# Second layer of a two-layer transformer kernel: one batch normalised earlier, two buffers doubled, the token mix moved to VectorE for six of eight batches, the last batch finished in two halves

### What is the reference?

```python
sa, ca, ga, sb, cb, gb = ...                              # six rows per batch
h = layernorm(x) * (1 + ca) + sa
# attention inside windows of 64 tokens, 16 heads of 8 channels
qkv = h @ W_qkv
q, k = _layernorm(q, ln_gamma, ln_beta), _layernorm(k, ln_gamma, ln_beta)   # over the 8 channels of a head
attn = softmax(q @ k^T)                                  # SCALE is 1
x = x + ga * ((attn @ v) @ W_proj + b_proj)
h = layernorm(x) * (1 + cb) + sb
# channel mix: each token with the token before it
xr = mu_r * h + (1 - mu_r) * h_prev
xk = mu_k * h + (1 - mu_k) * h_prev
x = x + gb * (sigmoid(xr @ W_r.T) * (square(relu(xk @ W_k.T)) @ W_v.T))
```

### What does the change do?

- Batch 2 gets its residual, its norm statistics and its normalisation in slots -16 to -14, with the first two batches; before, in slots -8 to -5. Its later steps, and those of batch 3, come one to two slots earlier. Its key and query transposes move from slots 11 and 12 to 9 and 10.
- The head variances and roots have two buffers each, so that one batch's root no longer waits for the batch before.
- For batches 0 to 5 the mix is made ahead of the product: ScalarE multiplies GT by mu (two 128x512 copies), VectorE adds the shifted GT times 1 - mu (two 128x512 operations), and TensorE then does one product for the key path and four for the gate path, where it did two and eight. Batches 6 and 7 keep the mix on TensorE. GT has two buffers.
- The steps of batch 6 behind its softmax are put into slots of their own. The last batch does everything behind its softmax in two halves of two tiles each (A, B), with its normalisation and its last addition on VectorE in place of GpSimd, and two stores.

The core of the diff:

```diff
@@ -1672,32 +1672,63 @@
 STEP1 = {"acc": (-3, 0), "stats": (-3, 2), "xn": (-3, 3), "hT": (-3, 6), "qk0": (-3, 7), "qk1": (-2, 0), "qk2": (-2, 1),
          "qk3": (-2, 2), "bias": (-2, 1), "rq0": (-2, 3), "newton": (-2, 4), "qkn": (-2, 7), "kT": (-1, 1), "qT": (-1, 2),
          "n0": (0, 5), "n1": (0, 7), "n2": (1, 1), "n3": (1, 3), "yT": (1, 4), "pj": (1, 6), "xn2": (1, 7),
-         "gT": (2, 3), "ck": (2, 4), "ka2": (2, 5), "cr": (2, 5), "kv": (3, 0), "xo": (3, 1)}
+         "gT": (2, 3), "xk": (2, 4), "xr": (2, 5), "ck": (2, 6), "ka2": (2, 7), "cr": (2, 7), "kv": (3, 0), "xo": (3, 1)}
+LAST = NB - 1
+END = NU * LAST
 FIRST1 = {("qkn", 1): 2, ("kT", 1): 3, ("qT", 1): 4,
-          ("hT", 2): 1, ("qk0", 2): 2, ("qk1", 2): 3, ("qk2", 2): 4, ("qk3", 2): 5, ("rq0", 2): 6, ("newton", 2): 7,
-          ("qkn", 2): 10, ("kT", 2): 11, ("qT", 2): 12,
-          ("stats", 3): 4, ("xn", 3): 5, ("hT", 3): 8, ("qk0", 3): 9, ("qk1", 3): 10, ("qk2", 3): 11, ("qk3", 3): 12,
-          ("rq0", 3): 13, ("newton", 3): 14, ("qkn", 3): 17, ("kT", 3): 18, ("qT", 3): 19,
-          ("bias", 0): 5, ("bias", 1): 6, ("bias", 2): 8, ("bias", 3): 9}
+          ("acc", 2): -16, ("stats", 2): -15, ("xn", 2): -14, ("hT", 2): 0, ("qk0", 2): 1, ("qk1", 2): 2, ("qk2", 2): 3, ("qk3", 2): 4,
+          ("rq0", 2): 5, ("newton", 2): 5, ("qkn", 2): 8,
+          ("stats", 3): 4, ("xn", 3): 4, ("hT", 3): 7, ("qk0", 3): 8, ("qk1", 3): 9, ("qk2", 3): 10, ("qk3", 3): 11,
+          ("rq0", 3): 12, ("bias", 0): 7, ("bias", 1): 10, ("bias", 2): 15, ("bias", 3): 22,
+          ("pj", LAST - 1): END + 5, ("xn2", LAST - 1): END + 6, ("gT", LAST - 1): END + 8, ("ck", LAST - 1): END + 10,
+          ("ka2", LAST - 1): END + 13, ("cr", LAST - 1): END + 14, ("kv", LAST - 1): END + 16, ("xo", LAST - 1): END + 17}
+TILES_OF = {"": (0, NT), "A": (0, 2), "B": (2, NT)}
+LATE = ["yT", "pj", "xn2", "gT", "ck", "ka2", "cr", "kv", "xo"]
+LATE_AT = {"A": (8, 9, 12, 15, 17, 18, 19, 21, 21), "B": (12, 13, 15, 18, 20, 21, 22, 23, 23)}
+PART_AT = {(kind + x, LAST): END + u for x in LATE_AT for kind, u in zip(LATE, LATE_AT[x])}
...
+def mixed_late(b):
+
+    return b >= LAST - 1
+
+
 def step1(kind, b):
 
+    if (kind, b) in PART_AT:
+        return PART_AT[kind, b]
+    if kind not in STEP1 or (b == LAST and kind in LATE) or (kind in ("xk", "xr") and mixed_late(b)):
+        return None
     n, u = STEP1[kind]
     return FIRST1.get((kind, b), NU * (b + n) + u)
+
+
...
             elif kind == "ck":
-                evacuated(pe, ("gT", b))
-                pe.wait_ge(S["wm"], 1)
-                for w in range(2):
-                    last = T_.matmul(m[:, :], WM[:, 1, w, :], GT[:, 1 - w:T + 1 - w], start=(w == 0), stop=(w == 1))
+                if mixed_late(b):
+                    evacuated(pe, ("gT" + x, b))
+                    pe.wait_ge(S["wm"], 1)
+                    for w in range(2):
+                        last = T_.matmul(m[:, c0:c1], WM[:, 1, w, :], GT[b % 2][:, c0 + 1 - w:c1 + 1 - w],
+                                         start=(w == 0), stop=(w == 1))
+                else:
+                    pe.wait_ge(S["xk"], b + 1)
+                    last = T_.matmul(m[:, :], WT[:, 1, :], xm[:, 1, :], start=True, stop=True)
             elif kind == "cr":
-                for i in range(NT):
-                    for w in range(2):
-                        last = T_.matmul(m[:, P * i:P * i + P], GT[:, P * i + 1 - w:P * i + P + 1 - w], WM[:, 0, w, :],
-                                         start=(w == 0), stop=(w == 1))
+                if not mixed_late(b):
+                    pe.wait_ge(S["xr"], b + 1)
+                for i in range(lo, hi):
+                    if mixed_late(b):
+                        for w in range(2):
+                            last = T_.matmul(m[:, P * i:P * i + P], GT[b % 2][:, P * i + 1 - w:P * i + P + 1 - w], WM[:, 0, w, :],
+                                             start=(w == 0), stop=(w == 1))
+                    else:
+                        last = T_.matmul(m[:, P * i:P * i + P], xm[:, 0, P * i:P * i + P], WT[:, 0, :], start=True, stop=True)
...
             elif kind == "gT":
                 full(act, u)
-                if b >= 1:
-                    full(act, ("ck", b - 1))
-                    full(act, ("cr", b - 1))
-                if b == 0:
+                if b < 2:
                     act.wait_ge(S["gz"], 1)
-                A_.activation(GT[:, 1:T + 1], m[:, :], ACT.Identity, bias=modT[:, 1, 3, b:b + 1],
+                else:
+                    act.wait_ge(S["xr"], b - 1)
+                A_.activation(GT[b % 2][:, 1 + c0:1 + c1], m[:, c0:c1], ACT.Identity, bias=modT[:, 1, 3, b:b + 1],
                               scale=modT[:, 1, 4, b:b + 1]).then_inc(free(u), 1)
+                if not mixed_late(b):
+                    evacuated(act, u)
+                    A_.activation(t1[:, 1, :], GT[b % 2][:, 1:T + 1], ACT.Copy, scale=g.mu[:, 1:2]).then_inc(S["t1"], 1)
...
+            for b in at1("xk", U):
+                if b >= 1:
+                    act.wait_ge(S["xr"], b)
+                A_.activation(t1[:, 0, :], GT[b % 2][:, 1:T + 1], ACT.Copy, scale=g.mu[:, 0:1]).then_inc(S["t1"], 1)
...
         def squares_sum(i, b):
             t = NT * b + i
             dve.wait_ge(S["sq"], t + 1)
-            if i == 0 and b >= 1:
-                dve.wait_ge(S["rq"], b)
-            V.tensor_reduce(var[:, i, :], sq[t % 2][:, :].rearrange("p (h d) -> p h d", d=DH), AX_X,
...
-                lk(V.tensor_scalar(var[:, :, :], var[:, :, :], 1.0 / DH, EPS, ALU.mult, ALU.add))
-                lk(V.tensor_scalar(half[:, :, :], var[:, :, :].bitcast(I32), 1, None, ALU.logical_shift_right))
-                if b >= 1:
-                    dve.wait_ge(S["qkn"], b)
-                V.tensor_scalar(rq[:, :, :].bitcast(I32), half[:, :, :], -1.0, RSQRT_MAGIC, ALU.mult,
+                v_ = var[b % 2][:, :, :]
+                lk(V.tensor_scalar(v_, v_, 1.0 / DH, EPS, ALU.mult, ALU.add))
+                lk(V.tensor_scalar(half[:, :, :], v_.bitcast(I32), 1, None, ALU.logical_shift_right))
+                if b >= 2:
+                    dve.wait_ge(S["qkn"], b - 1)
+                V.tensor_scalar(rq[b % 2][:, :, :].bitcast(I32), half[:, :, :], -1.0, RSQRT_MAGIC, ALU.mult,
                                 ALU.add).then_inc(S["rq0"], 1)
                 if b == 0:
                     dve.wait_ge(S["rq0"], 1)
...
+            for b in at1("xk", U):
+                dve.wait_ge(S["t1"], 2 * b + 1)
                 if b >= 1:
+                    full(dve, ("ck", b - 1))
+                V.scalar_tensor_tensor(xm[:, 1, :], GT[b % 2][:, 0:T], m1[:, 1:2], t1[:, 1, :], ALU.mult, ALU.add
+                                       ).then_inc(S["xk"], 1)
+            for b in at1("xr", U):
+                dve.wait_ge(S["t1"], 2 * b + 2)
+                if b >= 1:
+                    full(dve, ("cr", b - 1))
+                V.scalar_tensor_tensor(xm[:, 0, :], GT[b % 2][:, 0:T], m1[:, 0:1], t1[:, 0, :], ALU.mult, ALU.add
+                                       ).then_inc(S["xr"], 1)
+            for b, x in late1("kv", U):
+                lo, hi = TILES_OF[x]
+                c0, c1 = P * lo, P * hi
+                u = ("kv" + x, b)
+                full(dve, u)
+                evacuated(dve, ("cr" + x, b))
+                if b >= 1 and x != "B":
                     dve.wait_ge(S["xo"], b)
-                V.scalar_tensor_tensor(OU[:, :, :].rearrange("p i d -> p (i d)"), RT[:, :], 1.0, m_of(("kv", b))[:, :], ALU.add,
-                                       ALU.mult).then_inc(free(("kv", b)), 1)
-            for b in at1("pj", U):
-                u = ("pj", b)
+                V.scalar_tensor_tensor(OU[:, lo:hi, :].rearrange("p i d -> p (i d)"), RT[:, c0:c1], 1.0, m_of(u)[:, c0:c1],
+                                       ALU.add, ALU.mult).then_inc(free(u), 1)
+                if x:
+                    evacuated(dve, u)
+                    V.tensor_tensor(rows(b, lo, hi), rows(b, lo, hi), OU[:, lo:hi, :], ALU.add).then_inc(S["xo"], 1)
...
+            for b, x in late1("xn2", U):
+                if mixed_late(b):
+                    lo, hi = TILES_OF[x]
+                    dve.wait_ge(S["rs2"], turn(b, x) - LAST + 1)
+                    if x != "B":
+                        full(dve, ("gT", b - 1))
+                    for i in range(lo, hi):
+                        last = V.tensor_scalar(xn2[:, i, :], X[:, NT * b + i, :], mv2[:, i, 0:1], rs2[:, i:i + 1],
+                                               ALU.subtract, ALU.mult)
+                    last.then_inc(S["xn2"], 1)
...
-            for b in at1("xo", U):
+            for b in [b for b, x in late1("xo", U) if not x]:
                 evacuated(pool, ("kv", b))
                 G.tensor_tensor(rows(b), rows(b), OU[:, :, :], ALU.add).then_inc(S["xo"], 1)
             for b in at1("bias", U):
@@ -2235,14 +2324,22 @@
             for b in at1("newton", U):
```

(122 more changed lines are left out.)

27 lines of the change are left out of this document (13 added, 14 removed).

### What did one profiled run look like?

The page is one execution under the profiler, slowest core; times in us unless marked ns, Lnnn a source line. Parts: engine busy times, 40 slices in busy tenths (PEclk is TensorE's granted clock), DMA queues, the critical chain, the costliest instruction groups (busy, mean ns, idle before and its releaser), DMA issues.

```text
span 978.0 us, 16352 instructions
## 1 busy us (share of the span) xinstructions
PE 824.1 (84%) x5918; PEld 400.0 (41%) x5918; DVE 572.1 (58%) x1480; ACT 440.4 (45%) x710; POOL 413.9 (42%) x539
## 2 busy tenths in 40 slices
PE   4687999899898989895888999789856679999885
PEld 3223333343333333333343454334434346666554
DVE  3676676657676767635677333300486567777741
ACT  1003554445454545471323433333246567776641
POOL 6221012323232322030005688887535676885323
PEclk9657999889999999996899998889968899999987
DMA  4211344134433132122101232333300111111100
GB/s 126 67 42 34 86 129 96 36 99 139 98 59 97 55 98 60 43 87 87 44 0 35 43 45 43 45 44 34 48 22 1 23 23 24 34 24 24 33 13 22
DMA packets 69095, 52.89 MB, mean 54 GB/s; under 512 B 20624, under 2 KB 62040, under 8 KB 68440
## 3 DMA queue, kind: packets, MB, share of 16 engines
q1 hardware_dynamic: 59160, 44.28, 17.6%
q0 software_dynamic: 9856, 7.58, 5.6%
HBM read 31.76 MB, written 18.23 MB: 51 GB/s over the span
## 4 chain that ended last, share of the span: by engine, by line
PE 50%; DVE 17%; POOL 13%; issue 8%; DMA 6%; ACT 3%; SPq 1%; POOLq 1%; DVEq 0%; ACTq 0%
PE bank L404 8%; POOL d_acc L1290 7%; PE bank L387 7%; DVE MX L793 6%; PE ps_s L362 5%; POOL XG L1280 3%; PE b1ps L1946 3%; PE b1ps L1935 3%; PE bank L407 2%; PE ps_s L371 2%; PE b1ps L1908 2%; PE ps_o L1494 2%; PE b1ps L1959 2%; DMA Q<-d_q 2%; PE ps_h L1482 1%
## 5 line engine op out<-in xcount | busy, mean ns | idle before, releaser
L793 DVE TENSOR_REDUCE MX<-bank 128x1 f32<-128x512 f32 (+3 forms) x352 | 216.2, 638 | 85.9 <-PE bank L407 81.6
L578 ACT ACTIVATE PR<-ps_s 128x1024 f32<-128x1024 f32 x160 | 158.9, 1023 | 155.5 <-PE ps_s L371 89.9
L404 PE MATMUL bank<-K,Q 96*128 96x512 bf16 (+3 forms) x512 | 136.4, 327 | 31.5 <-DVE MX L793 16.6
L404 PEld LDWEIGHTS bank<-K,Q 96*128 96x128 bf16 x512 | 44.5, 102 | 153.8 <-DVE MX L793 112.9
L362 PE MATMUL ps_s<-Q,K 99*128 99x512 bf16 x320 | 97.4, 393 | 1.8 <-DMA Q<-d_m 1.8
L1290 POOL DMA_INDIRECT d_acc<-Y,idx x56 | 87.6, 1565 | 20.3 <-issue 16.5
L407 PE MATMUL bank<-maskT,identb 128*128 128x128 bf16 (+2 forms) x352 | 92.7, 263 | 0.0
L1494 PE MATMUL ps_o<-H,w 128*128 128x512 f32 x176 | 91.5, 672 | 0.0
L387 PE MATMUL bank<-PR,VE 128*32 128x512 f32 x640 | 90.4, 639 | 0.0
L1280 POOL DMA_INDIRECT XG<-d_tab,idx x56 | 54.0, 965 | 77.6 <-DVE idx L1395 61.2
L1614 ACT ACTIVATE H<-ps_h,b1T 128x512 f32<-128x512 f32 x88 | 60.4, 687 | 42.2 <-PE ps_h L1482 40.0
(11 more groups left out here) (333 smaller groups left out, 1388.8 us busy)
## 6 DMA issues: line engine op xcount, KB each, us to landing
Q<-d_q SPq DMA_DIRECT2D x24, 384.0 KB
d_q<-qs SPq DMA_DIRECT2D x24, 128.0 KB, 2.3
X<-L_attn_x SPq DMA_DIRECT2D x8, 256.0 KB, 4.7
w<-L_ffn_W SPq DMA_DIRECT2D x8, 256.0 KB, 3.5
d_acc<-zrow SPq DMA_DIRECT2D x1, 2048.0 KB, 9.4
w<-L_ffn_W SPq DMA_DIRECT2D x1, 2048.0 KB, 9.4
AC<-d_acc SPq DMA_DIRECT2D x8, 256.0 KB, 2.8
y<-X SPq DMA_DIRECT2D x8, 256.0 KB, 2.3
```

The lines of the kernel that those rows point to most:

```text
L404: nc.tensor.matmul(ps_mx[G % 2][:, x * w:(x + 1) * w], Q[b % QB][0:KR, h, P * g:P * g + P], K[b % QB][0:KR, 0:w], start=(x == 0), stop=Fal ...
L578: nc.scalar.activation(PR[t % 2][:, 2 * half:2 * half + 2, :], ps_s[half][:, :].rearrange("p (a f) -> p a f", a=2), ACT.Exp, scale=DH ** - ...
L793: nc.vector.tensor_reduce(MX[b % 2][:, c:c + len(hs)], ps_mx[G % 2][:, 0:len(hs) * w].rearrange("p (x w) -> p x w", w=w), AX_X, ALU.max).t ...
```

### How fast was the old version?

| what | before |
|---|---|
| median of 3 runs (lowest to highest) | 979.48 us (976.18 to 981.32) |
| the profiled execution: own time | 979.78 us |
| the profiled execution: span | 978.0 us |
| granted TensorE clock, mean of the span | 0.904 |
| PE busy | 824.1 us (84%) |
| DVE busy | 572.1 us (58%) |
| ACT busy | 440.4 us (45%) |
| POOL busy | 413.9 us (42%) |

### What did the forecast say?

TensorE was taken as the limit in the second layer's middle, busy 20.00 of 20 us. Gains of 7 us (middle), 6 us (opening) and 9 us (end), together 22 us, took 979.5 to 957.5 us, range 948 to 970.

### Did it help?

Change in run time: -3.0%.

| what | before | changed |
|---|---|---|
| median (lowest to highest) | 979.1 us (976.18 to 981.32), 4 runs | 951.83 us (943.88 to 964.75), 4 runs |
| ratio, 95% interval | | 0.9696 (0.9629 to 0.9763) |
| span of the profiled execution | 978.0 us | 963.0 us |

The kernel is 3.0% faster, by 2.4 to 3.7%: about 29.8 us (979.1 times 0.0304). The profiled execution of the changed kernel is its slowest, 964.75 us, which the ratio leaves out. Its excess lies ahead of the change: in the first layer TensorE stands for 9.07 us where the profile shows nothing it waits for, and the second layer's first root on GpSimd starts at 724.21 us, against 712.52 before. Line L1847 of before and L1884 of after issue it.

What follows compares the result with a forecast made beforehand.

Steps and rivals of the forecast that it cites:

- Its three places: Second layer's middle, opening and end, forecast to gain 7, 6 and 9 us, together 22 us.
- the third size, 7 us for the mix: Second layer's middle: 7 us forecast from halving key and gate products for six batches, out of 11.3 us saved on TensorE.
- Middle, predicted 7 of a possible 11.3 us: Second layer's middle: TensorE saves about 1.88 us for each of six batches, 11.3 us in all; 7 us counted.
- in-order queues that full will not let every saving through: Middle: ScalarE and VectorE, at some 85 to 90% of the shorter period, let 7 of 11.3 us through.
- Opening, predicted 6 us: Second layer's opening: batch 1's keys about 3 us sooner, batch 2's key wait removed, less early work; net 6 us.
- The set-back of the first scores: Opening: batch 2's addition and statistics, placed in front of the first scores, cost 1 to 2 us.
- The second wait: Opening: TensorE's 4.04 us standstill for batch 2's keys, to go whole because they start two slots sooner.
- End, predicted 9 us (24.5 to about 15): From last transposes to span's end: halves cut 24.5 to about 15 us, with some delay from batch 6; gain 9 us.
- The mechanism named: End: the first half runs while the softmax drains, the second has operations half as long; about 15 us remain.
- The way to the other side: Added ScalarE and VectorE operations delay 48 softmax slots, early work delays the opening, tail only interleaves: near 986 us; slower: 0.03.

### Why was the prediction right?

The forecast was 957.5 us (948 to 970), 22 us less; measured were 951.8 us and a gain of some 29.8 us by the ratio, inside the range. Its three places were the right ones, but the opening and the end were worth more than it gave them, and the third size, 7 us for the mix, came near the measured one by luck.

**The main cause of the gain** is not TensorE's saved work. It is waiting removed ahead of the full pipeline and behind it, and the low clock that went with it. The whole change took 26.7 us out of the second layer, counted from its first root on GpSimd (265.5 to 238.8). With the opening's slots of batches 2 and 3 put back alone, the second layer took 251.3 us in place of 238.8, so they are worth 12.5 us. With the end put back alone it took 249.5 us, 10.7 more. With the mix put back on TensorE alone it took 245.0 us, 6.2 more, of which 1.0 lies ahead of the first mix and is scatter. The three add up to 29.4, more than the 26.7 of the whole. TensorE's idle time fell by 6.2 us in slots 0 to 24 (20.0 to 13.8) and by 8.5 us behind slot 63, the last softmax slot (13.9 to 5.4). Its busy time fell by 6.0 and 5.1 us there; in that lie batch 0's mix and the granted clock, 0.83 to 0.89 in slots 0 to 8, 0.94 to 0.99 in slots 8 to 16 and 0.76 to 1.00 behind slot 63.

**Middle, predicted 7 of a possible 11.3 us: near in size by luck, and wrong for the place.** The 7 was a guess at how much of the saving the queues let through. TensorE is the limit there, as said, busy for 90.9 of 94.8 us in slots 24 to 56, where four of the six batches are mixed, and it lost 7.1 us of work in them. Yet the stretch became 1.4 us shorter (2.3 to 2.4 in two of three other traces with the same code there). The step that "in-order queues that full will not let every saving through" holds, and more strongly than it was counted: TensorE's waits for ScalarE's softmax copy went from 1.7 to 7.7 us there, and the new copies of 0.72 us, which stand in ScalarE's queue ahead of it, are half of that: with them left out those waits were 4.7 us, and the stretch went from 93.4 to 90.9 us, 1.5 us below the shortest trace of equal code. With VectorE's added operations left out the waits were 7.8 us and the stretch 92.4, within the 1.0 us by which equal code differs. Why 4.7 us of waits stay without the copies is not explained. VectorE and ScalarE were expected to be busy for some 85 to 90% of the shorter period; they were for 83 and 78%. In the two stretches with one mixed batch each, putting the mix back on TensorE cost 1.3 and 1.9 us, near the 1.88 that TensorE saves on a batch. But with the opening's slots as before, a mix off TensorE gave nothing in the first (25.9 us either way), and with the end as before 0.8 us in the second (19.7 to 18.9). What a batch's mix is worth there depends on the slots around it.

The Trainium skill, "VectorE: DVE Perf Modes", section "The TRN2 errata — SBUF-src ops pay a fixed extra latency per instruction", gives ScalarE a fixed part of 224 cycles from SBUF and 172 from PSUM beside the elements, at 1.2 GHz. By that a copy of 512 from SBUF takes 0.61 us, as an estimate, and one from PSUM 0.57. This trace has 0.72 us for the new copies and 0.58 for those from PSUM: the second agrees, the first is 0.1 us longer, and the measurement decides.

**Opening, predicted 6 us: the mis-sized term; 11.4 us were measured, 12.5 with the slots put back.** The 11.4 are 2.9 up to slot 8, 5.8 in slots 8 to 16 and 2.7 in slots 16 to 24. The set-back of the first scores was taken as 1 to 2 us and was 0.8 (29.9 to 30.7 us from the second layer's first root on GpSimd to slot 0). Batch 1's keys were taken to come 3 us sooner, and came 2.4 sooner, since GpSimd no longer normalises batch 2 ahead of batch 1's Newton steps; the wait for them stayed as long (5.2 and 5.4 us), as it just begins and ends earlier. The second wait, for batch 2's keys, went whole, as said: these keys start 8.7 us sooner. It was priced at its 4.04 us of the chain, where TensorE's idle time in slots 8 to 16 fell by 5.0 us (6.0 to 1.0) and that stretch by 5.8, at a granted clock of 0.99 in place of 0.94. Left out altogether was slots 16 to 24, 2.7 us shorter. With the new opening's slots, mixing batch 0 ahead of the product accounts for 1.3 of these, by the run with the mix on TensorE; the other steps that move are batch 3's scaling and transposes of keys and queries, out of slots 17 to 19 into 15 to 18, and how much of the rest is theirs was not tested apart. Nor was the early normalising tested apart from the earlier slots of batches 2 and 3.

**End, predicted 9 us (24.5 to about 15): right in mechanism, too small.** From the last transposes the old kernel needed 24.5 us, the new one 12.9 (950.1 to 963.0), 11.6 less. With the whole end put back alone the second layer grew by 10.7 us. The mechanism named, two halves that overlap, is 6.3 us by the run with the last batch in one piece; VectorE in place of GpSimd and batch 6's changed slots are 4.5, not tested apart. The sum took each half's operations as half as long, which leaves the last batch's key product at 3.76 us for both halves together; they took two times 1.10 us, since they ran at the higher clock. Before, TensorE stood for 6.0 us in one wait for GpSimd's normalising, the granted clock fell from 1.00 to 0.50 (1.2 GHz) in that wait, and the key product ran at it. In halves the longest standstill between matmuls behind slot 63 was under 2 us and the granted clock was 1.00. The Trainium skill says in "TensorE: Matmul & The Clock Gate", section "What's actually happening", that the throttled clock is the default, and that activity releases it. The trace agrees at this place: the clock was 0.50 behind the standstill, and 1.00 again from 972 us on, after the key product and gate products had run. The 13.6 us by which the stretch behind slot 63 became shorter hold some luck too: before, the clock was 0.50 for batch 6's key product too (3.75 us, 1.98 after), behind waits of only 1.28 and 0.47 us, and with the old end put back the same product, behind waits of 1.41 and 0.47 us, ran at 1.00 (1.96 us). That part was not the halves' doing as far as the runs show, and its cause stays open.

The way to the other side, that ScalarE's and VectorE's additions would delay the softmax's loop by more than TensorE saves, did not come about, but much of it is real: 5.7 of the 7.1 us that TensorE saved in the middle did not shorten it.

### What carries over to other kernels?

Where the busiest engine of a full pipeline hands work to the others, look at what stands in their queues ahead of the pipeline's own step: 7.1 us less of matmuls gave 1.4 us here. Look at the filling and the draining of a pipeline first; there the engines wait for one another in a chain. Preparing a batch ahead of the first scores, with earlier slots for it and the next, gave 12.5 us here, and the new end, of which the halves are 6.3 us, gave 10.7. A wait's length in the chain need not be all that its removal gives: a wait of 4.04 us went, and its stretch became 5.8 us shorter, at a granted clock of 0.99 in place of 0.94.

### What did the runs show of the hardware that was not expected?

- The granted clock behind the last slot was 0.76 before, 0.88 with the old end in the changed kernel, 0.92 in one piece on VectorE, and 1.00 in halves. It is not the halves alone: in halves with the mix of all batches on TensorE it was 0.90, with 0.50 for some 2 us right behind a wait of 1.67 us for ScalarE. Behind a wait of 1.43 us at the same place the changed kernel kept 1.00.
- The fixed cost of halving is small: ScalarE's yT copy is 0.58 us for 512 elements and 0.39 for 256, so two halves cost 0.2 us more.
- The old end took 35.3 us in the kernel before and 32.5 in the changed one, at granted clocks of 0.76 and 0.88: batch 6's key product, the same matmuls, took 3.75 us in one and 1.96 in the other. The last batch's ran at the lower clock in both (3.76 and 3.69).
- The first layer, whose code is the same in all eight kernels, ended anywhere from 712.2 to 724.2 us (the second layer's first root). This scatter is larger than the mix's whole effect, and only stretches counted from that root compare such kernels.
